# Early-fusion transformer on one core: the first layer's attention, output projection, routing and shared expert put into one software-pipelined stage

**Profiler page.** How to read it: one execution, slowest core, us unless ns; L and a number is a source line. 1 busy time by engine, 2 the same in 40 slices (tenths; PEclk the granted TensorE clock), 3 DMA queues, 4 the chain that set the end, 5 groups by cost and what they waited for, 6 DMA issues and landing times. The chain is left out here.

```text
span 2442.6 us, 39465 instructions
## 1 busy us (share of the span) xinstructions
PE 1851.5 (76%) x9923; PEld 1248.6 (51%) x9924; DVE 1017.4 (42%) x2943; ACT 625.8 (26%) x1471; POOL 599.6 (25%) x534
## 2 busy tenths in 40 slices
PE   8956589898676753998374689986958506999998
PEld 6723244443353433887242566654646404667665
DVE  5544566661555541444374556632242001222222
ACT  1112155572212210222132235441222101111111
POOL 2222200001167774545112000010002440221211
PEclk9855588896677766999687669897978857999999
DMA  4333979720220004999244967604002324222221
GB/s 100 115 93 88 93 78 105 92 34 0 73 66 3 3 3 106 259 256 226 79 109 81 81 56 65 57 2 176 15 18 59 78 63 160 33 33 35 33 33 27
DMA packets 202698, 188.75 MB, mean 77 GB/s; under 512 B 54000, under 2 KB 181604, under 8 KB 198419
## 3 DMA queue, kind: packets, MB, share of 16 engines
q1 hardware_dynamic: 152578, 165.65, 34.2%
q0 software_dynamic: 50064, 22.43, 6.9%
HBM read 118.05 MB, written 83.46 MB: 82 GB/s over the span
## 5 line engine op out<-in xcount | busy, mean ns | idle before, releaser
L917 DVE TENSOR_REDUCE a_nmax<-a_ps 111x1 f32<-111x333 f32 (+2 forms) x768 | 296.3, 440 | 185.7 <-PE a_ps L789 102.0
L892 ACT ACTIVATE a_probs<-a_pt 111x333 f32<-111x333 f32 (+2 forms) x768 | 252.3, 403 | 317.4 <-PE a_pt L805 167.5
L785 PE MATMUL a_ps<-a_kst,a_qst 96*111 (+3 forms) x768 | 202.1, 345 | 105.6 <-DMA a_kst<-split 91.4
L785 PEld LDWEIGHTS a_ps<-a_kst,a_qst 96*111 (+1 forms) x768 | 104.1, 147 | 226.0 <-issue 184.0
L1165 POOL DMA_INDIRECT disp<-r_row_now,r_slot_now x144 | 196.4, 1364 | 70.0 <-issue 67.6
L801 PE MATMUL a_pt<-a_qst,a_kst 99*111 (+3 forms) x768 | 181.2, 321 | 14.6 <-DMA a_qst<-rowmax 14.2
L2128 PE MATMUL e_ph<-w1s,e_xT 128*128 x392 | 180.2, 603 | 0.6 <-ACT e_xT L2182 0.6
L2148 PE MATMUL e_py<-e_w2s,e_g 128*128 x784 | 177.4, 379 | 1.0 <-DVE e_g L2220 1.0
L2255 POOL DMA_INDIRECT out<-e_y,e_who x49 | 75.7, 1546 | 351.7 <-DVE e_y L2226 351.7
L2148 PEld LDWEIGHTS e_py<-e_w2s,e_g 128*128 128x128 f32 x784 | 145.2, 190 | 19.4 <-issue 1.7
L764 POOL COPY a_values<-v 111x384 f32 (+1 forms) x32 | 16.1, 508 | 524.3 <-PE a_po L821 524.3
(11 more groups left out here) (291 smaller groups left out, 3119.6 us busy)
## 6 DMA issues: line engine op xcount, KB each, us to landing
e_w<-in_w SPq DMA_DIRECT2D x64, 352.0 KB
disp<-empty SPq DMA_DIRECT2D x15, 1088.0 KB, 7.5
a_qst<-split SPq DMA_DIRECT2D x96, 166.5 KB, 7.6
a_kst<-split SPq DMA_DIRECT2D x96, 166.5 KB, 14.8
e_x<-disp SPq DMA_DIRECT2D x113, 136.0 KB, 2.1
e_w<-in_w SPq DMA_DIRECT2D x64, 176.0 KB
w1s<-in_ew SPq DMA_DIRECT2D x8, 1024.0 KB, 16.2
e_w2s<-in_ew SPq DMA_DIRECT2D x8, 1024.0 KB, 12.7
```

The costliest lines, as they stand in the source:

```text
L785: mm = nc.tensor.matmul(p_s[:, j, 0:w], qst[0:KROWS, ds(n % ring, 1), h, TP * j:TP * j + TP].rearrange("p a n -> p (a n)"), kst[0:KROWS, d ...
L892: nc.scalar.activation(probs[h % (2 * NGROUP)][:, i, q0:S], p_t[:, i, q0:S], ACT.Exp).then_inc(exp_made, 1)
L917: nc.vector.tensor_reduce(nmax[:, j, h:h + 1], p_s[:, j, 0:w], AX_X, ALU.max, negate=True).then_inc(s_max, 1)
```

**Starting point.**

- median of three runs: 2439.03 us
- profiled execution: 2444.43 us, span 2442.6 us, mean granted clock of TensorE 0.807
- PE busy: 1851.5 us (76% of the span)
- DVE busy: 1017.4 us (42%)
- ACT busy: 625.8 us (26%)
- GpSimd (POOL) busy: 599.6 us (25%)
- scatters of routing on GpSimd (L1165): 144 of 1364 ns, 196.4 us
- maxima of both attention stages on DVE (L917): 768 of 440 ns, 296.3 us
- waits of the first scores for a loaded stack (L785, before DMA): 91.4 us

**Reference program.**

```python
h = tok_layer(x)                                  # 8 images -> 8 x 256 x 256
h = concatenate([h, txt], axis=1)                 # B = 8 batches of S = 333 tokens, D = 256
h = h + L0_attn(layernorm(h))                     # 16 heads of 16, low-rank projections
h = h + L0_ffn(layernorm(h))                      # 64 experts, top 6, and a shared expert
h = h + L1_attn(layernorm(h))                     # causal, rotary
h = h + L1_ffn(layernorm(h))                      # 8 experts, top 2, and a shared one

def L0_attn(x):                                   # the part after q, k, v
    attn = softmax(einsum('bhqd,bhkd->bhqk', q, k) * scale)
    out = einsum('bhqk,bhkd->bhqd', attn, v).transpose(0, 2, 1, 3).reshape(B, S, D)
    return (out @ basis_o.T) @ (amp_o * cos(phase_o)).T          # rank 32

def L0_ffn(xf):
    scores = softmax(xf @ gate_w.T)                              # T x 64
    idx = top_k(scores + gate_b, 6)
    weights = take(scores, idx)
    # each expert takes its first CAP = 128 tokens; the others are dropped
    xb[e, pos] = xf[tok]
    h = silu(xb @ w1[e].T) * (xb @ w3[e].T)
    y[tok] += (h @ w2[e].T) * weights
    z = (silu(xf @ ws1.T) * (xf @ ws3.T)) @ ws2.T                # shared expert
    return y + z
```

**Patch.**

`attention`, `attention_out` and `route_and_share0` of the first layer become one stage, `attention_beside` with `OutputRouteShare0`. While PE makes the scores of batch `it` and the shifted scores of batch `it - 1`, each head also takes one of 16 slices of the output projection, routing and shared expert of batch `it - 2` (of `it - 3` for the last four slices). PE does the slice between the second and the third tile of a head's shifted scores. There are eight banks of PSUM: three for the scores, two for the shifted scores (three before), one for the outputs and two for all of the side work. The stacks of q and k have a ring of two batches and not of three, and are loaded by halves.

The form of the side work changes too. SiLU is written as 0.5 x (1 + tanh(x / 2)) with tanh of ScalarE; the shared expert goes in three chunks of 128, 128 and 96 hidden units and not four of 88; the six chosen experts are found by marking the six largest and comparing, with all 64 scores sent in each row (321 numbers and not 272), and the slots are the six largest of a key. Each batch's h with its shared expert is stored to the first sum buffer, which is then read straight into `t.h`. The filling of the dispatch buffers moves: the first is filled, and waited for, in the token layer, the second in the rotary stage. The attention of the second layer is as before.

```diff
+CHUNKS0 = [(i, min(128, 2 * I0 - i)) for i in range(0, 2 * I0, 128)]
...
+TID0 = D + E0
+ROW0 = TID0 + 1
...
-    for d in t.sum0:
-        sp.dma_start(d[0:T, :].rearrange("(g p) d -> p g d", p=TP), t.empty[0:TP, 0, 0:D].unsqueeze(1).to_broadcast([TP, G, D])).then_inc(t.sem.cleared, 16)
...
+            clear_sums(sp, t)
+            sp.wait_ge(t.sem.prefilled, 16 * BLOCKS0)
...
-def route_and_share0(nc, io, t, new_sem, ctx):
...
+def attention_beside(nc, t, name, causal, side, new_sem, ctx):
...
+    ring, n_banks = 2, 2
...
+    AHEAD = 4
+    LAST = side.SLICES - (NH - AHEAD)
...
+    def stages(it):
+        return it < B, 1 <= it <= B, 2 <= it <= B + 1, 3 <= it <= B + 2
+    STEADY = (True, True, True, True)
+    def beside(work, engine, it, h, third, fourth):
+        if h >= AHEAD and third:
+            work(engine, it - 2, h - AHEAD)
+        if h < LAST and fourth:
+            work(engine, it - 3, h + NH - AHEAD)
...
+            def load_stacks(n, half):
+                if not isinstance(n, int) or n >= ring:
+                    sp.wait_ge(t_made, NT * (NH * (n - ring) + NHALF * (half + 1)))
+                sp.wait_ge(stack_loaded, 16 * n_stack * (halves * n + half))
...
+            def batch(it, first, more, fourth):
+                if fourth:
+                    side.sync(sp, it - 3)
+                for half in range(halves):
+                    if first:
+                        rows_of_maxima(it, half)
+                    if more:
+                        load_stacks(it + 1, half)
...
+            def shifted_scores(n, h, tiles):
+                m = NH * n + h
+                for i in tiles:
+                    if h % NHALF == 0 and i == 0:
+                        pe.wait_ge(max_loaded, 16 * (halves * n + h // NHALF + 1))
+                    pe.wait_ge(exp_made, NT * m + i + 1)
...
+            def batch(it, first, second, third, fourth):
+                for h in range(NH):
+                    if second:
+                        shifted_scores(it - 1, h, (0, 1))
+                    beside(side.tensor, pe, it, h, third, fourth)
+                    if second:
+                        shifted_scores(it - 1, h, (2,))
+                    if first:
+                        scores(it, h)
+                    group = h // NGROUP - 1
+                    if group >= 0 and second:
+                        group_behind(it - 1, group, h % NGROUP)
+                    if group < 0 and third:
+                        group_behind(it - 2, groups - 1, h % NGROUP)
...
+            with pe.Fori(3, B) as it:
+                batch(it, *STEADY)
+            for it in range(B, B + 3):
+                batch(it, *stages(it))
...
+            def batch(it, first, second, third, fourth):
+                for h in range(NH):
+                    if h % NGROUP == NT:
+                        if h >= NGROUP and second:
+                            copy_outputs(it - 1, h // NGROUP - 1)
+                        if h < NGROUP and third:
+                            copy_outputs(it - 2, groups - 1)
+                    if second:
+                        exponentials(it - 1, h)
+                    beside(side.scalar, act, it, h, third, fourth)
...
+            def batch(it, first, second, third, fourth):
+                for h in range(NH):
+                    if h % NGROUP == NT:
+                        if h >= NGROUP and second:
+                            normalize(it - 1, h // NGROUP - 1)
+                        if h < NGROUP and third:
+                            normalize(it - 2, groups - 1)
+                    if first:
+                        maxima(it, h)
+                        if h % NHALF == NHALF - 1:
+                            cut_maxima(it, h // NHALF)
+                    beside(side.vector, dve, it, h, third, fourth)
...
+class OutputRouteShare0:
+    SLICES = 16
...
+    TURN_ATT, RANK, OUT, INVERT, NORM, TURN_X, LOGITS, UP, DOWN, SHARE = 0, 1, 2, 4, 6, 7, 8, 9, 12, 14
...
+    def sync(self, sp, m):
+        t = self.t
+        sp.wait_ge(self.z_added, m + 1)
+        for p0, p1 in ((0, 96), (96, TP)):
+            sp.dma_start(t.sum0[0][ds(S * m, S), :].rearrange("(j p) d -> p j d", p=TP)[p0:p1, :, :],
+                         t.h[p0:p1, ds(NT * m, NT), :]).then_inc(self.based, 16)
...
+    def scatter(self, pool, m, first, count):
+        t = self.t
+        pool.wait_ge(self.slots_ready, m + 1)
+        settle(pool, t)
+        for one in range(first, first + count):
+            j, k = one // K0, one % K0
+            self.nc.gpsimd.indirect_dma_start(t.disp0, bass.IndirectOffsetOnAxis(ap=self.slots[:, j, k:k + 1], axis=0),
+                                              self.rows[:, j, :], None, bounds_check=E0 * CAP - 1,
+                                              oob_is_err=False).then_inc(self.sent, 16)
+    def pool(self, pool, m, k):
+        nc, t = self.nc, self.t
+        if k == self.INVERT:
+            pool.wait_ge(self.stats_ready, m + 1)
+            pool.wait_ge(self.xn_ready, m)
+            settle(pool, t)
+            t.pool.did(nc.gpsimd.tensor_scalar(self.var[:, :], self.mv[:, :, 1], EPS, None, ALU.add))
+            t.pool.wait()
+            nc.gpsimd.tensor_tensor(self.rstd[:, :], self.var[:, :], t.half[0:TP, 0:NT], ALU.pow).then_inc(self.rstd_ready, 1)
+        if k >= self.DOWN:
+            self.scatter(pool, m, 2 * (k - self.DOWN), 2)
+        if k < 5 and (not isinstance(m, int) or m > 0):
+            self.scatter(pool, m - 1, 8 + 2 * k, 2)
...
+    def tensor(self, pe, m, k):
+        nc, t = self.nc, self.t
+        if k == self.TURN_ATT:
+            pe.wait_ge(self.o_free, NH // NGROUP * (m + 1) + 1)
+            pe.wait_ge(self.z_added, m)
+            for c in range(2):
+                for j in range(NT):
+                    mm = nc.tensor.transpose(self.p[:, c, TP * j:TP * j + TP], self.att[:, j, 128 * c:128 * c + 128], t.ident[0:TP, 0:TP])
+            mm.then_inc(self.att_read, 1)
+        if k == self.RANK:
+            pe.wait_ge(self.aT_ready, m + 1)
+            for c in range(2):
+                mm = nc.tensor.matmul(self.p[96:128, 0, 0:S], t.basis_o[:, c, :], self.xT[:, c, :], start=(c == 0), stop=(c == 1))
+            mm.then_inc(self.r_made, 1)
+        if k == self.OUT:
+            pe.wait_ge(self.r_ready, m + 1)
+            for j in range(NT):
+                mm = nc.tensor.matmul(self.p_three[:, j, :], self.rT[96:128, TP * j:TP * j + TP], t.holo[96:128, :], start=True, stop=True)
+            mm.then_inc(self.y_made, 1)
...
+        if self.UP <= k < self.UP + len(CHUNKS0):
+            c = k - self.UP
+            i0, rows = CHUNKS0[c]
+            if c == 0:
+                pe.wait_ge(self.lg_shifted, m + 1)
+            else:
+                pe.wait_ge(self.g_ready, len(CHUNKS0) * m + c)
+            for w, (weights, made) in enumerate(((self.ws1, self.h1_made), (self.ws3, self.h3_made))):
+                for i in range(2):
+                    mm = nc.tensor.matmul(self.p[0:rows, w, 0:S], weights[:, i, i0:i0 + rows], self.xT[:, i, :], start=(i == 0), stop=(i == 1))
+                mm.then_inc(made, 1)
+        if k == self.DOWN:
+            pe.wait_ge(self.g_ready, len(CHUNKS0) * (m + 1))
+            pe.wait_ge(self.taken_ready, m + 1)
+            pe.wait_ge(self.counted, m)
+            for j in range(NT):
+                nc.tensor.matmul(self.p_lg[:, j, :], self.before[:, :], self.taken[:, j, :], start=True, stop=False)
+                for i in range(j):
+                    nc.tensor.matmul(self.p_lg[:, j, :], self.ones[:, :], self.taken[:, i, :], start=False, stop=False)
+                mm = nc.tensor.matmul(self.p_lg[:, j, :], self.ones[:, :], self.taken_before[:, :], start=False, stop=True)
+            mm.then_inc(self.pos_made, 1)
+        if self.DOWN <= k < self.DOWN + NT:
+            j = (1, 2, 0)[k - self.DOWN]
+            if j == 0:
+                pe.wait_ge(self.pos_read, m + 1)
+            for c, (i0, rows) in enumerate(CHUNKS0):
+                mm = nc.tensor.matmul(self.p_three[:, j, :], self.g[0:rows, c, TP * j:TP * j + TP], self.ws2[0:rows, c, :],
+                                      start=(c == 0), stop=(c == len(CHUNKS0) - 1))
+            if k == self.SHARE:
+                mm.then_inc(self.z_made, 1)
...
+    def vector(self, dve, m, k):
+        nc, t = self.nc, self.t
+        def step(ins):
+            t.dve.did(ins)
+            t.dve.wait()
+        if k == self.OUT:
+            dve.wait_ge(self.y_made, m + 1)
+            h = t.h[:, ds(NT * m, NT), :]
+            nc.vector.tensor_tensor(h, h, self.p_three, ALU.add).then_inc(self.y_added, 1)
+            dve.wait_ge(self.y_added, m + 1)
+            settle(dve, t)
+            for j in range(NT):
+                t.dve.did(nc.vector.bn_stats(self.stats[:, j, :], t.h[:, ds(NT * m + j, 1), :].rearrange("p a d -> p (a d)")))
+            t.dve.wait()
+            dve.wait_ge(self.rstd_ready, m)
+            settle(dve, t)
```

(119 more changed lines are left out.)

529 lines of the change are left out of this document (337 added, 192 removed).

**Effect.** The edit cost 1.1% of the run time.

The changed kernel takes 2466.62 us (median of four runs, 2462.86 to 2476.28) against 2441.16 us for the kernel before (the median, with a fourth run added). The ratio is 1.0112, with a 95% interval of 1.0067 to 1.0156: slower by 1.1%, where 2282 us had been forecast. The profiled execution has a span of 2463.6 us and a mean granted clock of 0.797.

The account below looks back on a forecast made before the run. PE (47 us) and DVE (44 us), waiting for each other, were to take 59 us a steady iteration and the merged stage 532 us, not some 700; 2439 - 170 + 13 = 2282 us, range 2205 to 2355.

Parts of the forecast that it names:

- the wait for the fills: Token stage: it now waits for the fills of the dispatch buffer, adding 5 us.
- PE: about 34 us of attention and 13 of side work at full clock.: Steady merged iteration: PE has 34 us of attention and 13 us of side work at full clock, 47 us.
- its way to a slower kernel: Merged stage: mutual waits keep PE at 0.50 clock, 47 us become 94, kernel about 2545 us; slower given chance 0.04.
- The two engines wait for each other in each head.: Merged stage: PE and DVE wait for each other, so 3.7 us a head and 59 us an iteration.
- Filling and draining: Ends of the merged stage: filling takes 32 + 36 + 52 us, draining 50 + 30 + 22 us.
- DVE's 44 us: Steady merged iteration: DVE has 24 us of maxima, 4 of cutting and normalizing, some 16 of side work.
- the second layer: Rotary stage: it takes the fills of the second dispatch buffer, adding 2 us.
- wider rows: Experts of the first layer: they read wider rows at a full DMA, adding 6 us.

**Why the prediction was wrong.**

**The main cause.** The merged stage takes as long as the three stages that it replaces, 691.9 us against 685.6 us, because PE stands in it for longer than before, 210.5 us against 176.2, and at a lower mean clock (0.71 against 0.75). The forecast had 517 us from the first score on. The five full iterations took 79 us more than forecast, the emptying of the pipeline at the end 64 us more, and the filling 32 us more. In a full iteration of 74.8 us PE is busy for 56.1 us at a mean clock of 0.77, where 47 at full clock had been forecast, and stands for 18.7 us.

Three edits show what the waits and the order cost. With the rows copied before they are scattered the kernel took 2421.62 us, with the scores made ahead of each slice 2424.9 us, and with both and the clearing of the sum buffers moved to the end of the stage 2369.7 us, each against 2466.62 us.

**The attention loop by itself.** It gave up one of its three PSUM banks for the shifted scores. With all side work left out it needs 57.3 us a batch, where the old one needed 34.3 us. PE stops in each head until ScalarE has emptied a bank (0.35 us in the trace), and the granted clock stays at 0.50, which is 1.2 GHz, where before it was 0.92 on average. With a third bank the same loop needed 41.0 us a batch (one run of each). The Trainium skill, "TensorE: Matmul & The Clock Gate", section "A second HAM failure mode: psum-queue depth-cycling", describes a kernel in which short idle gaps between groups of matmuls that cycle through PSUM banks make the clock go to and fro between half and full. These runs agree in that the clock rose when the stops were gone; here it did not go to and fro with two banks but stayed at half, and went to and fro with three (0.76 on average). In the changed kernel this holds for the second iteration, which has no side work yet: 54.6 us at a clock of 0.50, where 36 us had been forecast and three banks gave 33.7. In the full iterations PE waits for a bank for only 2.3 us each, and what a third bank would give there no run shows.

**Why slower and not the same.** The clearing of the sum buffers was moved from the routing stage, where nobody waited for SyncE, to the end of the token layer, ahead of a barrier. It holds SyncE for 35.66 us there. With the clearing alone moved to the end of the merged stage the kernel took 2437.47 us, 0.9985 of the kernel before. The prediction had put 5 us there for the wait for the fills, which cost at most 4.0 us, and gave the clearing no term, though the kernel before showed it, off the path, at 39.46 and 49.23 us.

**"PE: about 34 us of attention and 13 of side work at full clock."** This is the step that failed: the sum of 47 us measured 56.1. Attention's part was 33.8 us, near the 34 that the forecast took over from the old loop. The side work was 22.3 us and not 13. The 13 us counted each matmul of fp32 operands in the source once, while the trace has two instructions for each (192 for the 96 of the shared expert's first half). And the full clock was assumed from one stretch of 20 us of the old loop, whose mean was 0.92; the mean over the five full iterations was 0.77. The forecast had named the low clock as its way to a slower kernel, at 0.50 throughout and 2545 us; the truth lay between. How much of the 9 us is the clock and how much the count stays open.

**"The two engines wait for each other in each head."** Right in kind. The forecast allowed 12 us an iteration for this. PE's waits for DVE sum to 8.5 us, of which 5.3 are one wait, for the marks of the chosen experts. The other 10 us of PE's 18.7 are waits that the forecast gave no term: 7.7 for the scatters and 2.3 for a bank. Making the scores ahead of the slice cut DVE's wait for scores from 85.6 to 50.3 us in a stretch of 320 us, and the kernel by 41.7 us, to 2424.9 us; it also took nearly all of the wait for a bank away.

**A wait that was missed.** The rows are normalized into the tile that the last batch's scatters still read. The prediction gave their landing no term. In each iteration DVE and PE stood some 8 us until the scatters had landed. With a copy of the rows, as the old kernel had, a full iteration took 68.5 us and not 74.8, and the kernel 2421.62 us, 45.0 us less.

**Filling and draining.** From the first score, the forecast had 120 us for the first three iterations, 295 for five full ones and 102 for the drain; measured were 151.8, 374.2 and 165.9. After the last shifted score 102 us pass in which PE is busy for 36 us: the last batch's slices follow one another with nothing beside them, PE stands once for 18.6 us, 14.7 of them until the scatters of the batch before have landed, and the last 18 scatters take 31 us on GpSimd alone. The drain was hardly shorter (163.7 us) with the clearing late, the rows copied and the scores first: there DVE waited for 16.3 us until GpSimd had issued 16 scatters of the batch before and computed the inverse deviations behind them.

**DVE's 44 us and the second layer** were about right: DVE was busy for 190.4 us in the five full iterations, or 38 us in each. The forecast multiplied mean durations, which overlap: by the busy time of the rows of before, 39.5 us for 90 maxima, 48 of them are 21 us and not 24. And what follows the first rotary projection changed by 3 us. From the experts' first row load to that projection 8.1 us less passed, where 6 us more had been forecast for wider rows. The experts themselves had nearly their old time (204.6 us against 205.9 from the first row load to the last matmuls); PE's gap between them and the rotary stage shrank from 36.05 to 29.25 us.

**The three repairs together** (clearing late, copied rows, scores first) gave 2369.7 us, 3% faster than before. That is 88 us short of the forecast. PE is then busy for 88% of the loop at 0.79 of its clock; a full iteration takes 66.4 us against the 59 of the forecast (37 us in five), and the drain, 62 us over its forecast, holds most of the rest. How much of this a third bank would give back in the full kernel stays open.

**What to carry to other kernels.**

When two stages are merged, time the loop that gives up room (a bank, a ring slot) by itself before adding the other's work: its old time and its old clock don't come along. Count PE's work in instructions of a trace, not in calls of the source. List everything that moves across a barrier, and price it in the queue that issues it, not only by the engines' busy time. And a tile that was a copy in the old kernel was often there to break a wait; dropping it puts a transfer's landing into the loop. Price the ends of the pipeline too: here the last batch's work on GpSimd stood behind 16 scatters of the batch before.

**What the runs showed that had not been expected.**

- A stop of 0.35 us in each head of 3.7 us, with PE busy for 91% of the time by the profile (308.56 of 340 us), went with a clock of 0.50 for the whole loop; without the stop the same work took 1.7 us a head at its quickest. PE's busy share said nothing of this, as at half clock the same work fills more of the time (308.56 us of busy time for 1219 instructions, against 184.76 for 1218 in the old loop at 0.92).
- Taking the 8 us wait for the scatters out left stretches of 14 to 24 us at a clock of 0.50 in each iteration: that wait alone was not what kept the clock down.
- Moving the clearing to the end of the merged stage was not free: beside it the wait for one batch's scatters to land was 24.6 us and not 16.9.
- A large transfer is issued quickly and holds up the one behind it: the clearing of 2.7 MB was issued in 0.29 us, and the transfer of 0.26 MB after it took 34.99 us to issue.

```profile
L109 SPq DMA_DIRECT2D sum<-blank x2: 629/17812/34994, 137.9 to 172.9; - x2
L107 SPq DMA_DIRECT2D sum<-blank x1: 289/289/289, 137.5 to 137.5; - x1
```
